# Expert stage of a fused kernel: bodies of three gathered and two dense positions instead of three and one

**Profile.** One profiled execution on the slowest core, in us unless ns is written; L12 is line 12 of the kernel. 1 busy time (PEld: TensorE's weight loads), 2 busy tenths in 40 slices (PEclk: granted clock), 3 DMA queues, 4 the chain that ended last, 5 costly groups with the idle time before them and its releaser, 6 DMA issues.

```text
span 9852.6 us, 181548 instructions
## 1 busy us (share of the span) xinstructions
PE 7385.2 (75%) x50642; PEld 6833.8 (69%) x50642; DVE 6313.6 (64%) x34073; ACT 4352.7 (44%) x13446; POOL 7028.0 (71%) x7037
## 2 busy tenths in 40 slices
PE   8976777777777777777777777777777777777774
PEld 8954776666777676666766766766767766666774
DVE  4577666666666666666666666666666666666663
ACT  2252544444444444444444444444444444444442
POOL 0054777777777777777777777777777777777777
PEclk9998888888888888888888888888888888888887
DMA  5523555555555555555555555555555555555554
GB/s 182 167 83 96 184 170 170 168 168 172 171 172 168 171 170 171 173 173 172 169 169 171 172 171 171 166 166 172 171 172 172 170 171 173 170 173 172 173 172 125
DMA packets 581800, 1635.65 MB, mean 166 GB/s; under 512 B 137620, under 2 KB 180888, under 8 KB 580632
## 3 DMA queue, kind: packets, MB, share of 16 engines
q0 software_dynamic: 328704, 898.02, 30.4%
q1 hardware_dynamic: 201024, 692.28, 22.0%
q10 hardware_dynamic: 51016, 32.95, 1.1%
HBM read 1585.48 MB, written 18.61 MB: 163 GB/s over the span
## 4 chain that ended last, share of the span: by engine, by line
POOL 64%; issue 20%; PE 3%; DVE 2%; DMA 1%; ACT 0%; POOLq 0%; DVEq 0%; ACTq 0%
POOL big L963 64%; PE ps L1174 1%; DMA big<-in_table,scratch 1%; PE ps L1136 1%; PE ps L1119 1%; DVE big L1359 0%; PE ps L1152 0%; DMA scratch<-hmid 0%; DVE scratch L1244 0%; POOLq L110 0%; PE ps L1164 0%; ACT scratch L1049 0%; DVE scratch L1239 0%; PE ps L1111 0%; POOLq L111 0%
## 5 line engine op out<-in xcount | busy, mean ns | idle before, releaser
L963 POOL DMA_INDIRECT big<-in_table,scratch x6848 | 6835.0, 998 | 2135.2 <-issue 2128.8
L1359 DVE CUSTOM_DVE_ANT_0 big<-big,scratch 128x128 f32<-128x128 f32 x6848 | 1529.1, 288 | 2075.4 <-DMA big<-in_table,scratch 1973.3
L1174 PE MATMUL ps<-big,scratch 128*128 128x128 f32 x13696 | 2074.1, 315 | 143.6 <-ACT scratch L1049 100.3
L1174 PEld LDWEIGHTS ps<-big,scratch 128*128 128x128 f32 x13696 | 1956.0, 227 | 221.5 <-ACT scratch L1049 98.2
L1049 ACT ACTIVATE scratch<-ident,scratch 128x128 f32<-128x128 f32 x6848 | 2092.1, 389 | 26.2 <-DVE scratch L1374 0.3
L1152 PE MATMUL ps<-scratch 64*128 64x128 f32 x8960 | 1309.7, 338 | 418.2 <-DVE big L1342 354.9
L1136 PE MATMUL ps<-scratch,big 128*128 128x128 f32 x8960 | 1294.8, 309 | 406.7 <-ACT big L1024 313.3
L1136 PEld LDWEIGHTS ps<-scratch,big 128*128 128x128 f32 x8960 | 1231.6, 221 | 460.2 <-ACT big L1024 334.0
L1152 PEld LDWEIGHTS ps<-scratch 64*128 64x128 f32 x8960 | 1167.6, 235 | 551.0 <-DVE big L1342 386.9
L1038 ACT ACTIVATE scratch<-scratch 128x8 f32<-128x8 f32 x856 | 177.9, 208 | 3062.6 <-DVE scratch L1366 3048.5
L1119 PE MATMUL ps<-keys,scratch 128*128 128x256 f32 x2272 | 790.2, 508 | 975.0 <-DVE scratch L1244 748.9
(11 more groups left out here) (108 smaller groups left out, 6149.1 us busy)
## 6 DMA issues: line engine op xcount, KB each, us to landing
big<-in_down_t SPq DMA_DIRECT2D x560, 512.0 KB
big<-in_up_t SPq DMA_DIRECT2D x560, 512.0 KB
big<-in_table,scratch POOLq DMA_INDIRECT x6848
big<-in_x SPq DMA_DIRECT2D x168, 448.0 KB, 3.9
scratch<-hmid ACTq DMA_DIRECT2D x177, 64.0 KB, 4.0
out_h<-scratch ACTq DMA_DIRECT2D x142, 64.0 KB, 2.3
big<-scratch SPq DMA_DIRECT2D x35, 256.0 KB, 2.3
scratch<-big SPq DMA_DIRECT2D x35, 256.0 KB, 2.3
```

What stands on the lines that cost most here:

```text
L963: pool.indirect_dma_start(out=rows[:, k, :], out_offset=None, in_=table, in_offset=bass.IndirectOffsetOnAxis(ap=experts[w.buf][:, k:k + 1] ...
L1174: last = pe.matmul(up_ps, diag[:, i * P:(i + 1) * P], rows[:, head * TOPK + k, D:ROW], start=(head == 0 and k == 0), stop=(head == HEADS - ...
L1359: last = dve.tensor_tensor_reduce(row, row, xn[w.buf], 1.0, 0.0, ALU.mult, ALU.add, x[:, k:k + 1])
```

**Timings so far.**

| what | value |
|---|---|
| median time | 9859.34 us |
| profiled execution, time and span | 9854.54 us, 9852.6 us |
| busy share: TensorE, VectorE, ScalarE, GpSimd | 75%, 64%, 44%, 71% |
| first and last gather start | 916.5 us, 9836.5 us |
| chain that ended last | GpSimd 64%, issue 20%, TensorE 3%, VectorE 2% |
| one body of 251 us (5251 to 5502): TensorE, VectorE, ScalarE, GpSimd busy | 190.82, 162.66, 117.44, 192.19 us |
| the same body: granted clock, DMA share, rate | 0.84, 0.56, 173 GB/s |
| TensorE, 5000 to 7000, scores (L1119) and queries (L1111) of 32 positions | 176.2 us, 70.1 us |
| VectorE, 5000 to 7000, 32 positions: best keys (L1239, L1244 search) | 107.8 us, 137.5 us |
| VectorE, the same: pairs' best (L1270, L1274 search), expert numbers (L1285, L1289, L1293) | 23.9, 38.7, 47.8, 47.7, 47.6 us |
| VectorE, the same, 191 heads: four small steps of a head (L1362, L1366, L1374, L1363) | 32.8, 32.4, 32.0, 30.3 us |

**Computes.**

```python
qh = (q_tok @ Wq.T + bq).reshape(-1, H, 2, HALF)           # 8 heads, two halves of 64
sub_scores = jnp.einsum('nhcf,hcef->nhce', qh, keys)        # 128 keys a half
s, idx = jax.lax.top_k(sub_scores, K)                       # K = 8
all_scores = (s[:, :, 0, :, None] + s[:, :, 1, None, :]).reshape(-1, H, K * K)
all_idx = (idx[:, :, 0, :, None] * E + idx[:, :, 1, None, :]).reshape(-1, H, K * K)
best_s, best_pos = jax.lax.top_k(all_scores, K)
indices = jnp.take_along_axis(all_idx, best_pos, axis=-1)   # 64 of 16384 experts a token
x = jax.nn.gelu(jnp.einsum('nd,nhkd->nhk', q_tok, w_down_embed[indices]))
vals = x * jax.nn.softmax(best_s, axis=-1)
out = jnp.einsum('nhk,nhkd->nd', vals, w_up_embed[indices])
```

**Patch.** A body now holds three gathered and two dense positions, one dense position in each 12 head times; the 142 positions are 28 bodies and two gathered ones in the tail, 86 gathered and 56 dense instead of 107 and 35. The 16 layout items stand in four half head times, four in each. The two sides of an item (row halves of 64) are interleaved in `lay_out` matmul by matmul, and the scores use two matmuls of 64 rows in place of one of 128 with zeros in the keys. A dense position's turned input has two buffers, and the rest of the diff moves loads, stores and preparations to the new positions.

```diff
-GATHERED = 3
-ROUND_POS = GATHERED + 1
+GATHERED, DENSE = 3, 2
+ROUND_POS = GATHERED + DENSE
...
+DENSE_STEPS = STEPS // DENSE
...
+PLACE_1, PLACE_2 = (2, 4, 5), (4, 5, 7)
+DENSE_PREPARED = {0: (3, 4, 1), 2: (6, 8, 2)}
+DENSE_LOADED = {1: (4, 8), 2: (7, 9)}
...
-DOWN_AT = {0: 3, 1: 2, 2: 3, 3: 3, 4: 3, 5: 2}
-UP_AT = {17: 2, 18: 2, 19: 3, 20: 3, 21: 2, 22: 2, 23: 2}
+DOWN_AT = {0: 4, 1: 3, 2: 3, 3: 3, 4: 3}
+UP_AT = {7: 3, 8: 3, 9: 3, 10: 3, 11: 4}
...
-LAY_AT = [12, 14, 16, 17, 18, 20, 21, 22, 23, 24, 25, 26, 28, 29, 30, 32]
-MAKE_AT = [9, 11] + LAY_AT[:-2]
-SCALE_AT = [11] + LAY_AT[:-1]
-WEIGH_AT = LAY_AT[1:] + [33]
+LAY_AT = [10] * 4 + [11] * 4 + [12] * 4 + [13] * 4
+FIRST_HOT_AT = 9
 HOT_BUFS = 3
...
+def hot_ahead(w, half_step):
+
+    first = range(HOT_BUFS) if w.dense and half_step % (2 * DENSE_STEPS) == FIRST_HOT_AT else ()
+    return [*first, *(c + HOT_BUFS for c in items_at(w, half_step) if c + HOT_BUFS < ITEMS)]
...
-                    last = pe.matmul(s_ps[:, 2 * i:2 * i + 2, :], qT[:, head * P:(head + 1) * P],
-                                     m.keys[:, head, :], start=True, stop=True)
+                    for c in range(2):
+                        part = slice(P // 2 * c, P // 2 * (c + 1))
+                        last = pe.matmul(s_ps[:, i, c, :], qT[part, head * P:(head + 1) * P],
+                                         m.keys[part, head, :], start=True, stop=True)
...
-                for side in range(2):
-                    part = slice(P // 2 * side, P // 2 * (side + 1))
-                    n = 2 * c + side
-                    pe.wait_ge(v_done, w.r * (2 * ITEMS) + (n + 1))
-                    if n == G_BANKS - 1:
-                        pe.wait_ge(dense_read, w.r + 1)
-                    for i in range(HOT):
-                        last = pe.matmul(work_ps[n % G_BANKS][:, i, :], hot1[c % HOT_BUFS][part, i * EXP:(i + 1) * EXP],
+                pe.wait_ge(v_done, w.d * (2 * ITEMS) + (2 * c + 2))
+                if c == G_BANKS // 2:
+                    pe.wait_ge(dense_read, w.d + 1)
+                for i in range(HOT):
+                    for side in range(2):
+                        part = slice(P // 2 * side, P // 2 * (side + 1))
+                        last = pe.matmul(work_ps[(2 * c + side) % G_BANKS][:, i, :],
+                                         hot1[c % HOT_BUFS][part, i * EXP:(i + 1) * EXP],
                                          hot2[c % HOT_BUFS][part, i * EXP:(i + 1) * EXP], start=True, stop=True)
-                    last.then_inc(g_made, 1)
+                        if i == HOT - 1:
+                            last.then_inc(g_made, 1)
...
             def items(w, half_step):
-                for c in items_at(WEIGH_AT, w, half_step):
+                laid = items_at(w, half_step)
+                for c in laid:
                     weigh_values(w, c)
-                for c in items_at(MAKE_AT, w, half_step):
-                    make_hot(w, c)
+                    if c + HOT_BUFS < ITEMS:
+                        make_hot(w, c + HOT_BUFS)
+                if not laid:
+                    for c in hot_ahead(w, half_step):
+                        make_hot(w, c)
```

More of the change, by code:

```diff
@@ L164, in build_embed @@
         N_CONST, N_POS_IN = 16 * 5, 16 * 2
-        N_WEIGHTS = 16 * (5 + len(attn_w) + 2)
+        N_WEIGHTS = 16 * (5 + len(attn_w) + 1)
         block = ctx.enter_context(nc.Block())
@@ L193, in _ @@
             act.dma_start(m.bq[:, :], bq).then_inc(weights_in, 16)
[L194 to L197, removed]
+            act.dma_start(m.keys[:, :, :], keysT).then_inc(weights_in, 16)
             act.sem_inc(act_copied, T_RING)
@@ L216, in _ @@
         def _(pool):
-            pool.memset(m.keys[:, :, :], 0.0).then_inc(zeroed, 1)
             pool.memset(m.ident[:, :], 0.0).then_inc(zeroed, 1)
-            pool.wait_ge(zeroed, 2)
+            pool.wait_ge(zeroed, 1)
             pool.affine_select(out=m.ident[:, :], in_=m.ident[:, :], compare_op=ALU.not_equal, fill=1.0,
@@ L739 @@
 STEPS = GATHERED * HEADS
+DENSE_STEPS = STEPS // DENSE
 NORM, SECOND_HALF, TOP_A, TOP_B, PAIRS_PHASE, INDEX = range(6)
-PREP_AT, DENSE_PREP_AT, SPLIT_AT = 5, 0, 6
+PREP_AT, SPLIT_AT = 5, 6
+PLACE_1, PLACE_2 = (2, 4, 5), (4, 5, 7)
+DENSE_PREPARED = {0: (3, 4, 1), 2: (6, 8, 2)}
+DENSE_LOADED = {1: (4, 8), 2: (7, 9)}
 HALF_HEADS = HEADS // 2
-SPLIT_STEP = (GATHERED - 1) * HEADS + SPLIT_AT
 CHUNK_BLOCKS = 8
@@ L759, with items_at @@
 ITEMS = P // (2 * HOT)
-DOWN_AT = {0: 3, 1: 2, 2: 3, 3: 3, 4: 3, 5: 2}
-UP_AT = {17: 2, 18: 2, 19: 3, 20: 3, 21: 2, 22: 2, 23: 2}
-LAY_AT = [12, 14, 16, 17, 18, 20, 21, 22, 23, 24, 25, 26, 28, 29, 30, 32]
-MAKE_AT = [9, 11] + LAY_AT[:-2]
-SCALE_AT = [11] + LAY_AT[:-1]
-WEIGH_AT = LAY_AT[1:] + [33]
-HOT_BUFS = 3
-def items_at(places, w, half_step):
-    return [c for c, p in enumerate(places) if w.dense and p == half_step]
+DOWN_AT = {0: 4, 1: 3, 2: 3, 3: 3, 4: 3}
+UP_AT = {7: 3, 8: 3, 9: 3, 10: 3, 11: 4}
+LAY_AT = [10] * 4 + [11] * 4 + [12] * 4 + [13] * 4
+FIRST_HOT_AT = 9
+HOT_BUFS = 3
+def items_at(w, half_step):
+    return [c for c, p in enumerate(LAY_AT) if w.dense and p == half_step % (2 * DENSE_STEPS)]
+def hot_ahead(w, half_step):
+    first = range(HOT_BUFS) if w.dense and half_step % (2 * DENSE_STEPS) == FIRST_HOT_AT else ()
+    return [*first, *(c + HOT_BUFS for c in items_at(w, half_step) if c + HOT_BUFS < ITEMS)]
 def share(table, at):
+    at %= DENSE_STEPS
     before = sum(n for s, n in table.items() if s < at)
@@ L793, in __init__ @@
         self.last = last
+        self.prepared_side = DENSE_PREPARED.get(buf, (0, 0, 0))[2] % DENSE
     def target(self, ahead):
@@ L799, in target, with enter, prepared_dense, loaded_dense @@
         return r * ROUND_POS + buf, buf, r
+    def enter(self, at):
+        self.side = at // DENSE_STEPS
+        self.d = self.r * DENSE + self.side
+    def prepared_dense(self):
+        place, pos, ahead = DENSE_PREPARED.get(self.buf, (0, 0, 0))
+        if not self.dense or not ahead or self.last and ahead == DENSE:
+            return None
+        return self.r * ROUND_POS + place, self.r * ROUND_POS + pos, self.r * DENSE + ahead
+    def loaded_dense(self):
+        after, pos = DENSE_LOADED.get(self.buf, (0, 0))
+        if not self.dense or not pos or self.last and pos >= ROUND_POS:
+            return None
+        return self.r * ROUND_POS + after, self.r * ROUND_POS + pos
     def preparations(self, head):
@@ L805, in preparations @@
         if head < PREP_AT:
-            phase, q, ahead = head + HEADS - PREP_AT, self.r * ROUND_POS + (2 + self.buf), 1
-            if not self.dense:
-                q -= 1
-        else:
[L810 to L817, removed]
+            phase, place, ahead = head + HEADS - PREP_AT, PLACE_1[self.buf], 1
+        else:
+            phase, place, ahead = head - PREP_AT, PLACE_2[self.buf], 2
+        to = self.buf + ahead
+        if not self.dense:
+            place = to
+        if self.last and to > GATHERED:
+            place = ROUND_POS + to - GATHERED
+        if phase <= INDEX and (to < TAIL_POS if not self.dense else not self.last or to < GATHERED + TAIL_POS):
+            found.append((self.r * ROUND_POS + place, phase, False) + self.target(ahead))
+        if self.prepared_dense() is not None and head < INDEX:
+            q, pos, _ = self.prepared_dense()
+            found.append((q, head, True, pos, GATHERED, None))
         return found
@@ L885, in build_experts @@
         xT = take(P)
-        dense_xT = take(P)
+        dense_xT = [take(P) for _ in range(DENSE)]
         qT = take(HEADS * P)
@@ L923, in build_experts @@
         q_ps = m.ps[:, 1, :].rearrange("p (h i) -> p h i", i=P)
-        s_ps = m.ps[:, 2:4, :].rearrange("p b (h e) -> p (b h) e", e=EXP)
+        s_ps = m.ps[:, 2:4, :].rearrange("p c (h e) -> p h c e", e=EXP)
         up_ps = m.ps[:, 4, 0:D]
@@ L935, in _, with stream @@
         def _(sp):
-            def stream(r):
+            def stream(d):
                 for c in range(ROUND_CHUNKS):
@@ L943, in stream @@
                     if 0 <= old < TABLE_CHUNKS:
-                        sp.wait_ge(s_made, r * S_BANKS + (old + 1) * (CHUNK_BLOCKS // BANK_BLOCKS))
+                        sp.wait_ge(s_made, d * S_BANKS + (old + 1) * (CHUNK_BLOCKS // BANK_BLOCKS))
                     else:
                         old = c if old < 0 else old - TABLE_CHUNKS + CHUNK_RING
-                        sp.wait_ge(up_used, r * TABLE_CHUNKS + (old + 1))
+                        sp.wait_ge(up_used, d * TABLE_CHUNKS + (old + 1))
                     sp.dma_start(ring[:, c % CHUNK_RING].rearrange("p b k -> p (b k)"),
                                  src[:, at:at + CHUNK_BLOCKS * P]).then_inc(chunk_in[c % CHUNK_RING], 16)
-            with sp.Fori(0, ROUNDS) as r:
-                stream(r)
+            with sp.Fori(0, ROUNDS * DENSE) as d:
+                stream(d)
         @block.gpsimd
@@ L1000, in store_and_load @@
```

(88 more changed lines are left out.)

10 lines of the change are left out of this document (5 added, 5 removed).

**Outcome.** The kernel now needs 7.7% more time.

The changed kernel takes 10621.72 us, the median of four runs (10615.61 to 10635.3), beside 9862.87 us for the kernel before: a ratio of 1.0771, 95% interval 1.0752 to 1.0789. It is 759 us slower; the forecast was 360 us faster. The profiled run has a span of 10613.8 us.

The account below looks back on a forecast made before the run. The prediction took bursts between TensorE and VectorE, followed by TensorE's other dense work, to bound each body: 933 us at the ends, 167 us for tail heads and 28 x 300 us gave 9500 us, range 9150 to 9860 us.

Parts of the forecast that it names:

- 313 us would have been no gain: Length a five-position body would have to reach for the change to gain nothing; the forecast expected about 300 us.
- GpSimd's pace: Gather issue at about 1.30 us each; 5504 gathers alone would end near 8100 us, which was not expected to hold.
- The bursts: Two per body: 16 items at 2.74 us of VectorE, 44 us, plus 9 us dot products; second 15 us more.
- TensorE's other work: Per dense position outside the bursts: dense_down, dense_up and head sums 80 us, queries and scores about 10 us.
- the 301 us of the forecast's body: Five-position body: bursts of 53 and 68 us plus 2 x 90 us, against 251 us for four positions before.
- the 1100 us that the forecast had for the ends and the tail: Time outside the 28 bodies: 933 us at the two ends and 167 us for 16 tail heads.
- The way to the other side that was named: In bursts, TensorE's waits keep it slow: an item takes 3.66 us, 0.92 us more, giving 10320 us; slower had 0.18.

**Why the prediction was wrong.**

The main cause of the measured outcome: with a dense position in every 12 head times, the body is as long as a chain of TensorE and VectorE, and no longer as long as GpSimd's gathers. That chain takes 342.9 us for five positions, where 313 us would have been no gain and GpSimd's pace 251 us. Two measurements show it. With half of the 16 layout items left out the kernel took 9273.55 us, 1348 us less, 3.0 us for each item, so an item is paid in full. And the same burst in a body with one dense position took 9822.84 us, against 9856.04 us for the kernel before in the same set of runs, because there GpSimd's gathers are longer than the chain (GpSimd waited 20.2 us in all for head sums).

- **GpSimd's pace would not hold, and the two bursts stand in the chain.** Right. The chain that ended last went from 64% GpSimd to 53% TensorE and 19% VectorE, and GpSimd waited 1760 us for head sums.
- **The bursts, put at 53 and 68 us as VectorE's busy time.** Measured were 63.9 and 65.2 us, 8 us more in all, and so small an error is in part luck. VectorE's work was less than the sum, 103.4 us for 121 us: the four operations of an item take 2.4 us in a row, where 2.74 us came from adding up their means, and two heads of dot products took 4.6 us, not 9 us. The other 25.6 us are idle time, for which the sum had nothing. At the full clock an item comes every 2.4 us, the pace of VectorE; at the low level every 2.91 us, as TensorE's 2.08 us of layouts and a wait of 0.83 us for the weighing follow each other.
- **"TensorE's other work", 90 us for each dense position.** This is the step that failed. It was summed from busy rows, as though TensorE ran from one matmul to the next: 180 us a body. Measured were 213.8 us, of which TensorE was busy 178.4 us and idle 35.4 us. So the work was sized rightly, and its waits were put at nothing. The largest, 16.1 us in the body shown, is a position load: a gathered position is loaded at the end of head 4 and normalised at the start of head 5, so VectorE, and TensorE behind it, sit out the landing three times a body. With the load done ahead into a buffer of its own the kernel took 10060.07 us, 562 us less, which is some 20 us a body. That is more than the wait itself, as the matmuls behind it ran at the low level too (a chunk of `dense_down` 3.69 us, elsewhere 1.95 us). The wait stood in the trace of before (VectorE's normalise waited 541.1 us for it), and cost nothing there that showed: GpSimd, the slowest, waited 6.4 us in all for head sums.
- **The rest of that step.** With the load ahead the kernel was still 2.07% slower than before, so the load alone does not turn the sign. In that kernel's body the work outside the bursts is 192.5 us, 12 us above the sum; TensorE is busy 172.5 us of it and idle 20.0 us. Its timeline has 8.0 us of this behind ScalarE's biased queries, 6.8 us as "issue" at the turn of the loop, 3.1 us behind ScalarE's gelu and 1.9 us behind the first scaled mask. In the trace of before TensorE waited for the queries (226.1 us), the gelu (313.3 us) and at the turn (90.9 us) as well. In all, the 301 us of the forecast's body, 8 us in the bursts and 34 us outside them make the 342.9 us. 28 such bodies and the 1100 us that the forecast had for the ends and the tail would be some 80 us more than was measured; which part was shorter was not followed up.
- **The way to the other side that was named**, that TensorE's waits in the burst keep it at the low level and an item takes 3.66 us, 10320 us in all. The granted clock in the bursts is 0.69 and 0.61, but an item took 2.91 us at the low level: the layouts of the two row halves ran beside each other, eight in 2.08 us there and in 1.16 us at the full clock, where the old order took 1.71 us. The kernel took longer than these 10320 us all the same, as they rest on the same 180 us for the other work. By the two distances of items the low level costs about 0.5 us for each item laid out at it; this is an estimate, and no run tried it by itself.

The Trainium skill, page "TensorEngine Tiling (Array Packing)", section "Key Properties", says that different tiles of the array can run their weight loads and matmuls in parallel. The trace agrees, with 1.16 us for eight layouts in alternating halves against 1.71 us in the order of before, both at the full clock:

```profile
5003.13 1.71 PE L1152 MATMUL ps<-scratch 64*128 64x128 f32 x16
```

Two other suspects were ruled out. With the table stream cut to an eighth the kernel took 10295.19 us, 327 us less than the changed one and still 4.45% slower than before; so the DMA engines do not set the body, though the stream lengthens the position loads. With the items spread over four head times in place of two it took 10869.7 us; so it is not the packing into a burst that costs. Why the spread form is slower than the changed kernel by 248 us was read only from TensorE's wait for the weighing (1531.3 us against 1189.6 us), and not tried by itself.

**What to carry to other kernels.**

When a change takes work from the engine that sets the pace, sum the next chain with its hand-overs, not only its busy rows: list every wait that stands in the old trace on the other engines, and ask which of them was hidden by the old pace. Here a load issued just before its use cost nothing that showed at first, and 562 us afterwards. A sum of busy times can come out near the measured time by errors that cancel, so compare its busy and idle parts one by one. A stage in which two engines hand small items to each other is paid for item by item once it is on the chain (3.0 us an item here), and buffers for another engine's rows hide it only where that engine's work is longer than the chain.

**What the hardware showed.**

A 64 KB load by ScalarE's queue landed after 5.5 us (median) while the tables streamed beside it, and after 2.5 us with the stream cut to an eighth; the stores after 6.4 and 2.8 us. The Trainium skill, page "Trainium Kernel Development and Optimization", section "Key Constraints", says that DMAs issued from the queues of SyncE, ScalarE and GpSimd all run on the same 16 DMA engines and interleave. The two landing times agree with that. So does the kernel with the load ahead: those of its copies whose landing the trace tells were issued in a burst, where the DMA share was 0.24, and landed after 1.9 us.

TensorE's granted clock was low where it had gaps. In `dense_up`, with TensorE at work for 37.41 of 37.84 us, it was 1.00; in the bursts, at work for 41.87 of 63.86 us and 40.06 of 65.20 us, it was 0.69 and 0.61, although the longer matmul times of the low level are themselves part of that busy time. In the second burst, after an idle time of 4.54 us, seven items in a row with waits of 0.83 us between them ran at 0.50 throughout (5281.55 to 5301.03 us). The turn of the loop was 4.9 us of "issue" idle on TensorE on average in the changed kernel (122.2 us in 25 waits, 5.8 us at the longest), and 3.2 us (79.3 us in 25) with the table stream cut to an eighth. It was there before the change as well (90.9 us in 32 waits, up to 5.5 us), when TensorE was 3% of the chain.
